# Selective-scan layer: the order of the state sum and the spread of B in TensorE's unit

**Profiler page.** One profiled execution on the slowest core, in us unless ns is written; L12 is line 12 of the kernel. 1 busy time (PEld: TensorE's weight loads), 2 busy tenths in 40 slices (PEclk: granted clock), 3 DMA queues, 4 the chain that ended last, 5 costly groups with the idle time before them and its releaser, 6 DMA issues. The chain is left out here.

```text
span 24446.0 us, 200601 instructions
## 1 busy us (share of the span) xinstructions
PE 21464.0 (88%) x56604; PEld 9732.6 (40%) x56604; DVE 22686.3 (93%) x19425; ACT 13728.1 (56%) x26642; POOL 19885.0 (81%) x10627
## 2 busy tenths in 40 slices
PE   3888888888888888888888888888889898888988
PEld 1444444444444444444444444433333333333333
DVE  7999999999999999999999999979999999999999
ACT  2666666666666666666666666633433334343343
POOL 3888888888888888888888888867777777777776
PEclk9999999999999999999999999999999999999999
DMA  3222222222222222222222222210000000000000
GB/s 148 83 82 82 82 82 82 83 82 82 82 82 82 84 82 82 81 82 82 82 82 83 83 81 82 83 38 27 27 30 27 30 27 30 27 27 30 27 30 24
DMA packets 474969, 1597.12 MB, mean 65 GB/s; under 512 B 37904, under 2 KB 237968, under 8 KB 338688
## 3 DMA queue, kind: packets, MB, share of 16 engines
q1 hardware_dynamic: 473856, 1584.29, 18.3%
HBM read 1445.74 MB, written 138.41 MB: 65 GB/s over the span
## 5 line engine op out<-in xcount | busy, mean ns | idle before, releaser
L532 POOL TENSOR_TENSOR hc<-hh,c_wide 128x1024 f32<-128x1024 f32 x4096 | 9625.9, 2358 | 1516.3 <-DVE hh L789 1500.2
L789 DVE TENSOR_TENSOR_SCAN hh<-dA_ps,hh 128x1024 f32<-128x1024 f32 x4096 | 9348.1, 2282 | 338.2 <-ACT dA_ps L584 338.2
L877 PE MATMUL y_ps<-hc,ident 128*128 128x512 f32 x13312 | 6427.0, 607 | 0.1
L584 ACT ACTIVATE dA_ps<-delta,decay 128x511 f32<-128x511 f32 x8192 | 5316.5, 681 | 1842.8 <-DVE hh L789 1827.0
L780 DVE TENSOR_TENSOR hh<-du,B_ps 128x1022 f32<-128x1022 f32 x4096 | 4923.0, 1202 | 689.8 <-PE B_ps L864 592.1
L877 PEld LDWEIGHTS y_ps<-hc,ident 128*128 128x128 f32 x13312 | 2589.7, 195 | 2411.6 <-issue 2261.2
L864 PE MATMUL B_ps<-bc,select 96*128 96x512 bf16 x4096 | 1619.4, 395 | 651.3 <-DVE hh L780 643.8
L1519 POOL TENSOR_TENSOR q_mid<-q_mid,src 128x1024 f32<-128x1024 f32 x384 | 907.8, 2364 | 1385.9 <-DVE q_mid L1587 1385.9
L910 PE MATMUL G<-xi,conv_of 128*128 128x512 f32 x4096 | 1947.9, 597 | 99.1 <-ACT z L691 69.2
L1750 PE MATMUL work_a<-sn,taps 128*128 128x508 f32 (+2 forms) x4608 | 2008.6, 588 | 15.7
L1750 PE MATMUL work_b<-sn,taps 128*128 128x508 f32 (+2 forms) x4608 | 2002.4, 587 | 3.4 <-ACT sn L1319 3.4
(11 more groups left out here) (200 smaller groups left out, 35151.2 us busy)
## 6 DMA issues: line engine op xcount, KB each, us to landing
c_wide<-c_dram SPq DMA_DIRECT2D x1024, 1024.0 KB, 4.6
xh<-x_dram SPq DMA_DIRECT2D x240, 384.0 KB, 4.7
stat_x<-in_x SPq DMA_DIRECT2D x32, 2048.0 KB, 8.3
xt<-in_x SPq DMA_DIRECT2D x128, 512.0 KB, 5.8
xr<-in_x SPq DMA_DIRECT2D x128, 512.0 KB, 5.8
x_dram<-x SPq DMA_DIRECT2D x128, 512.0 KB, 6.7
xres<-x_dram SPq DMA_DIRECT2D x128, 512.0 KB, 5.6
out<-ot SPq DMA_DIRECT2D x128, 512.0 KB, 3.2
```

Source lines behind the costliest of these rows:

```text
L532: tt(hc[:, v % HC], hh[:, v % HH], c_wide[:, v // CG % 2, v % CG].unsqueeze(1).broadcast_to([P, MH, T]), ALU.mult).then_inc(hC_done.sem, 1)
L584: last = nc.scalar.activation(dA_ps[:, v % 2, k, 1:T], delta[:, t % 2, m, 1:T], ACT.Exp, scale=decay[:, m, n:n + 1])
L789: nc.vector.tensor_tensor_scan(states, dA_ps[:, v % 2].rearrange("p k t -> p (k t)"), states, 0.0, ALU.mult, ALU.add).then_inc(scan_done.s ...
L877: last = nc.tensor.matmul(y_ps[:, k], ident[:], hc[:, v % HC, k], start=(n == 0), stop=(n == N - 1))
```

**Timings so far.**

- time, median of 3 runs (lowest to highest): 24455.0 us (24445.91 to 24457.65)
- the profiled execution's own time: 24447.79 us
- its span: 24446.0 us
- VectorE (DVE) busy: 22686.3 us, 93%
- TensorE (PE) busy: 21464.0 us, 88%
- GpSimd (POOL) busy: 19885.0 us, 81%
- ScalarE (ACT) busy: 13728.1 us, 56%
- granted TensorE clock, mean: 0.971 of full speed

**Task.**

```python
def step(h, inp):                     # d_inner = 512, N = 16 states, L = 16384 positions
    u_t, d_t, B_t, C_t = inp
    dA = jnp.exp(d_t[..., None] * A)
    h = dA * h + (d_t * u_t)[..., None] * B_t[:, None, :]
    y = jnp.einsum('bdn,bn->bd', h, C_t)
    return (h, y)
...
xz = x @ in_proj_w.T                  # projections, a short convolution, silu before the scan
y = selective_scan(xs, delta, A, Bm, Cm, D)
y = y * jax.nn.silu(z)
return y @ out_proj_w.T               # then a residual, layer norm and a projection
```

**Modification.** The sums come before the spread.

In TensorE's list for a unit, `spread_B(v + 2)` stood first, then the sums whose unit is not the first of a half, then the stage. Now the sums stand first, then the spread, then the stage. A sum of the first state of a half stays behind the stage. Waits and instructions are otherwise the same.

```diff
@@ -1032,13 +1032,13 @@
             if v == 0:
                 spread_B(0)
                 spread_B(1)
-            if is_chunk(g) and v + 2 < NG * NU:
-                spread_B(v + 2)
             ahead = [v - 3, v - 2] if s % N == 1 else [] if s % N == 2 else [v - 3]
             turns = [y for y in ahead if 0 <= y < NG * NU and not joins_next(y)]
             for y in turns:
                 if y % N:
                     add_y(y)
+            if is_chunk(g) and v + 2 < NG * NU:
+                spread_B(v + 2)
             stage(g, s)
             for y in turns:
                 if y % N == 0:
```

**Predicted.** VectorE was taken to set the pace in the scan layer. Terms of 0.58 + 1.01 - 0.50 = 1.09 us a chunk, some 140 us over 128 chunks and a little more, gave 24600 us, range 24470 to 24760 us.

**Effect.** Change in run time: +1.3%.

| | before | after |
|---|---|---|
| time, median of 4 runs each | 24454.43 us | 24781.31 us (24779.67 to 24781.51) |
| ratio, 95% interval | | 1.0134 (1.0117 to 1.0152) |
| span of the profiled execution | 24446.0 us | 24779.7 us |
| VectorE's wait for the spread, ahead of its products | 592.1 us | 1187.1 us |
| VectorE's wait for the decay, ahead of its scans | 338.2 us | 33.9 us |

The account below looks back on a forecast made before the run.

Parts of the forecast that it names:

- Step 1: Spread behind the transposes that wait for ScalarE: a sum put between ends it later, so its product loses 0.58 us a chunk.
- a little more: Addition to the some 140 us over 128 chunks, where the delay is passed on through TensorE-bound units; no size given.
- Step 2: Spread at 8092.36, already behind one sum: a second sum delays its end to 8094.46, so its product loses 1.01 us.
- Step 3: Spreads following units without a sum come earlier, so the product's wait of 0.50 us at 8120.12 should go.
- Step 4: TensorE's sums: GpSimd should have each sum's input ready in time; no cost was counted for it.
- The rival: Sums in TensorE's idle time start stages and ScalarE earlier; half of 592.1 us goes, about 24160 us; faster by over 0.2%: 0.16.

**Why the prediction was right in direction and too small.**

The forecast was 24600 us, 0.6% slower, with 24760 us as the upper end. The kernel took 24781.31 us, 1.34% slower.

**The main cause.** Sums moved ahead of the spread fill TensorE's waits for VectorE, and the waits for ScalarE further on become longer, with a sum and the spread right behind them. In its turn of unit 26 TensorE waits for ScalarE ahead of the transposes; in the next turn it issues a sum and then the spread for the product of unit 29. That wait went from 2.19 us in the mean of the chunks (1.62 us in the chunk that the prediction looked at) to 3.33 us. In a chunk of the changed kernel the granted clock was 0.57 in the 4 us that follow (1.00 in one before the change), the sum took 3.19 us in place of 1.72, and the product of unit 29 waited 1.98 us in the mean of the chunks, where it had not waited at all. With matmuls of zero weight added in that wait, and the new order kept, the sum was back at full clock in every chunk counted, the product waited 0.53 us, and the kernel took 24663 us, 118 us less than the changed kernel. Giving that wait its old sum back, which is the one unit's old order, also took 24664 us. The clock in this one place is thus the largest single part of the 327 us that an experiment isolated. It is not the whole.

The prediction held VectorE's wait for the spread to be the only place where the change could act. It acted in two more: over the whole execution the sums themselves took 161 us longer, and VectorE's wait for the decay, ahead of its scans, became 304 us shorter.

On this the Trainium skill, page "TensorE: Matmul & The Clock Gate", section "Why this matters for your kernels", advises against idle gaps between bursts of matmuls because the clock goes back to its lower rate. This trace agrees in unit 26, where the sum behind the wait ran slowly in none of 98 chunks before the change and in 90 of 96 after it. It also shows that the length of one wait does not settle it: the kernel before ran a sum slowly behind a wait of 1.81 us elsewhere, in 88 of 97 chunks.

**Step 1: a sum that waits behind the ScalarE-bound transposes delays product 29 by 0.58 us. Right in kind, mis-sized.** With the clock held it was 0.53 us, about as summed. The prediction took the sum's length, 1.72 us, from a row at full clock and did not ask whether the longer wait would leave the clock there. Measured: 1.98 us, of which 1.45 us are the clock. The forecast also had "a little more" where the delay is passed on. That was too little: product 30 waits 1.31 us where it had not waited, and with the clock held in unit 26 still 1.18 us, so this part is not that clock's. About as much comes back further on, where the scan of unit 2 waited 1.24 us for its decay before the change and nothing after it; that the one wait stands in for the other was not tried.

**Step 2: a second sum ahead of the spread delays product 6 by 1.01 us.** It rose from 0.33 to 1.66 us, by 1.33 us. The means mix two kinds of chunk. Where the projection that stands ahead ran at full clock, the product waited nothing before the change and 0.80 us after it: that is the order's part, somewhat less than summed. Where the projection ran at the lower clock, the product waited 0.52 us before and 2.24 us after. That clock came about as often before (62 of 98 chunks) as after (58 of 97), but with the second sum ahead of the spread it cost more. With added matmuls that held the clock in all chunks but one, the product waited 0.82 us, which confirms the order's part.

**Step 3: 0.50 us come back where the unit has no sum.** Right and somewhat low: products 11 and 13 together waited 0.78 us a chunk before and nothing after.

**Step 4: "GpSimd should have each sum's input ready in time." Wrong in one unit.** The pair of unit 15 is ready some 0.5 us late, and the sum that waits for it now holds up the spread of unit 19. With the spread put first again in that unit alone the kernel took 24696 us, 85 us less. That term was missing from the sum.

**The rival: stages start earlier and VectorE's other waits shrink.** That did happen, but for less than the waits for the spread grew: VectorE's wait for the decay fell from 338 to 34 us, at the scans of unit 27 (1.41 to 0.26 us a chunk) and unit 2 (1.24 us to nothing). In the traces, the sum now fills a wait of 1.81 us ahead of the spread of unit 26, behind which the kernel before had run a sum slowly (3.04 us in the mean). In the 9 of 97 chunks where that sum had run at full clock, the scan of unit 27 waited 0.26 us, as it does after the change, and in the other 88 it waited 1.53 us. (The chunk from which the prediction took its first sum is one of the nine, so it was not a typical one.) That the filled wait is what freed the decay of unit 27 was read from the traces and not tried. What the scans gave back covers half of the 595 us that the waits for the spread grew.

**What the order does in a TensorE-bound stretch.** With the spread put first again in units 27 to 30, products 29 and 30 waited 1.56 us less and products 1 to 3 waited 1.50 us more. The kernel took 24695 us, 87 us less. That gain stands at product 6, where the clock was down in 31 of 97 chunks in place of 58, and the wait was shorter even at full clock (0.44 us in place of 0.80).

**What stays open.** With the filled wait in unit 26, the spread first in unit 17 and the added matmuls in unit 2 together the kernel took 24528 us, 253 of the 327 us back. What is left shows at product 6, 1.95 us a chunk, where the clock was down in 88 of 97 chunks. Whether the new order would cost nothing if the clock held there as well was not shown.

**What to carry to other kernels.**

When work is moved into an engine's idle time, look at the next wait on the same engine: it can grow by a good part of the moved work (2.19 to 3.33 us here in the mean, for a sum of 1.72 us), and on TensorE what follows a longer wait may run at half the clock. Price the moved work at the clock it will meet in its new place, not at the clock of the old row. And when an instruction is put ahead of one that the bound engine needs, check each of its waits, the rarest too: one pair in a chunk that was half a microsecond late cost 85 us here.

**What the runs showed of the hardware.**

- The clock's level at one place depended on what was changed far from it. When the wait in unit 26 was filled, the projection of unit 2, some eight units later, was at the lower clock more often (85 of 96 chunks in place of 58 of 97; product 6 waits 2.37 us in place of 1.66); when the wait in unit 2 was shortened, the sum behind the transposes of unit 26 was slow in 95 of 96 chunks in place of 90, and product 29 waited 2.53 us in place of 1.98. A local repair gave back 118 us in the one case and 24 us in the other.
- The length of a wait did not settle the clock behind it. In the kernel before, the wait of unit 26 was 2.6 us in 72 of 98 chunks, and the sum behind it ran at full clock in all of them; a wait of 1.81 us for VectorE ahead of the spread of unit 26 was followed by a slow sum in 88 of 97 (3.04 us in the mean, 1.88 at full clock). In the changed kernel a wait of 2.28 us ahead of the spread of unit 21 left the transposes in this chunk at 1.06 us, where they take 0.60 at full clock:

```profile
8065.67 0.57 PE L864 MATMUL B_ps<-bc,select 96*128 96x512 bf16 x1 [2.28 <-DVE hh L780]
8066.02 1.06 PE L979 MATMUL G<-ident,z 128*128 128x128 f32 x4
8066.88 4.74 PE L877 MATMUL y_ps<-hc,ident 128*128 128x512 f32 x8
```

- Matmuls whose weights are all zero in the wait of unit 26 kept the clock up at least as well as a real sum did: the sum behind it was slow in none of 97 chunks against 10 of 97, and the kernels took 24663 and 24664 us.
